# Radix-2 block transforms, a finer order of the work, and a first chunk's decays taken from TensorE

## What was changed

Tokens of a block are held so that even and odd ones stand in slices of their own (slice 2h+e holds tokens of half h and parity e). A transform is then half as many matmuls for the even tokens and half for the odd ones over half of the frequencies; the sum of both gives the lower half of the spectrum, the difference the upper. The inverse folds the accumulated halves first. The even half is copied from PSUM by ScalarE, and the sum and difference are taken on VectorE. The pick factor moves from the filter's spectrum to the filter. The first chunk's decays are spread by a matmul of ones with a diagonal, not read back from DRAM, and its part of the carried state, zero, is left out. Positions are given in eighths of a slot, one for each piece and block; the filter's transforms, the turns of later input blocks and other pieces get new places. ScalarE loads its function tables by hand, one for exp and log together. The table G and the inverse's are half as large, and G is loaded earlier.

```diff
-        GI = rows[:, :].rearrange("p (h q r s n) -> p h q r s n", h=2, q=2, r=2, s=S)
+        GI = rows[:, 0:4 * NH * P].rearrange("p (g r s n) -> p g r s n", g=2, r=2, s=S)
...
-        G = sb("G", [P, S, 2, 2, 2, P])
+        G = sb("G", [P, 2, 2, 2, 2, P])
...
-        def at(c, half, lag, last_lag):
-
-            return [i for i in range(NBK)
-                    if 2 * (c - CPB * (i + 1)) + half == (last_lag if i == NBK - 1 else lag)]
+        STEP, LAST_SLOT = 8, 29 * 8
+        PE_STATE = 2
+        PE_SCAN = 0
...
+        PE_FILTER = (17, 19, 22, 23, 24, 26, 36, 39)
+        PE_FFN = (92, 118, 159, 194)
...
+        PE_DFT0 = (112, 141, 192, 223)
+        PE_DFT1 = (116, 159, 195, 224)
...
+        DVE_FFN = (102, 120, 155, 180)
...
+        DVE_CONV0 = (134, 159, 184, 210)
+        DVE_CONV1 = (135, 159, 194, 213)
...
+            def first_decays():
+
+                dve.wait_ge(ld_masks, 16)
+                dve.wait_ge(daz_ready, 1)
+                dve.tensor_tensor(DIAG, IDENT4.rearrange("p (h t) -> p h t", t=P),
+                                  DAZ[:, 0, :].unsqueeze(2).broadcast_to((P, NH, P)), ALU.mult).then_inc(diag_ready, 1)
...
+            def block_spectrum(i):
+
+                dve.wait_ge(s1_even, i + 1)
+                dve.wait_ge(s1_psum, 2 * (i + 1))
+                order.add(dve.tensor_tensor(ZS[:, 0], ZS[:, 1], DFT_B[1], ALU.add))
+                acc_done['z'] = order.value
+                dve.tensor_tensor(ZS[:, 1], ZS[:, 1], DFT_B[1], ALU.subtract).then_inc(s1_taken, 1)
...
+            def fold():
+
+                dve.wait_ge(dve_order, max(acc_done[0], acc_done[1]))
+                dve.tensor_tensor(FOLD[:, 0], ACC[:, 0], ACC[:, 1], ALU.add).then_inc(acc_ready, 1)
+                dve.tensor_tensor(FOLD[:, 1], ACC[:, 0], ACC[:, 1], ALU.subtract).then_inc(acc_ready, 1)
...
-            def filter_spectrum(n):
-
-                i, h = divmod(n, 2)
-                act.wait_ge(f3_psum, n + 1)
-                act.activation(VF[:, i, h].rearrange("p r n -> p (r n)"), F3_B[n % PART][:, :],
-                               ACT.Copy, scale=PICK[:, 0, i:i + 1]).then_inc(v_spec, 1)
+            def block_even(i):
+
+                act.wait_ge(s1_psum, 2 * i + 1)
+                if i >= 1:
+                    act.wait_ge(zs_read, i)
+                act.activation(ZS[:, 1], DFT_B[0], ACT.Copy).then_inc(s1_even, 1)
...
+            def spread_decays():
+
+                need(ones_ready, 6)
+                need(diag_ready, 2)
+                pe.matmul(DAR_B[:, :], ONES[:, :], DIAG.rearrange("p h t -> p (h t)"), start=True, stop=True)\
+                    .then_inc(dar_psum, 1)
...
-            def block_dft(i):
-                if i == 0:
-                    pe.wait_ge(xn_ready, PAIRS)
-                    pe.wait_ge(z_silu, PAIRS)
+            def block_dft(i, e):
+                (bank0_read, bank1_read)[e]()
+                sent["dft%d" % e] += 1
                 for h in range(2):
-                    if i >= 1:
-                        pe.wait_ge(s1_taken, 2 * (i - 1) + h + 1)
-                    for s in range(S):
-                        pe.wait_ge(n3_ready, S * i + s + 1)
-                        for q in range(2):
-                            for r in range(2):
-                                mm = pe.matmul(DFT_B[h][:, r, q * P:(q + 1) * P], G[:, s, h, q, r, :], N3[:, s, :],
-                                               start=(s + q + r == 0), stop=(s + q + r == S + 1))
-                    mm.then_inc(s1_psum, 1)
+                    need(n3_ready, S * i + 2 * e + h + 1)
+                    for g in range(2):
+                        for r in range(2):
+                            mm = pe.matmul(DFT_B[e][:, r, g * P:(g + 1) * P], G[:, e, h, g, r, :], N3[:, 2 * h + e, :],
+                                           start=(h + g + r == 0), stop=(h + g + r == 3))
+                mm.then_inc(s1_psum, 1)
...
-            for h in range(2):
-                pe.wait_ge(acc_ready, h + 1)
+            for e in range(2):
+                pe.wait_ge(acc_ready, e + 1)
                 for u in range(2):
-                    for s in range(HALF):
-                        o = s * D
-                        for q in range(2):
-                            for r in range(2):
-                                mm = pe.matmul(INV_B[u][:, o:o + D], GI[:, h, q, r, u * HALF + s, :],
-                                               ACC[:, h, r, q * D:(q + 1) * D],
-                                               start=(h + s + q + r == 0), stop=(h + s + q + r == 4))
-                    if h == 1:
+                    for g in range(2):
+                        for r in range(2):
+                            mm = pe.matmul(INV_B[u][:, e * D:(e + 1) * D], GI[:, g, r, 2 * u + e, :],
+                                           FOLD[:, e, r, g * D:(g + 1) * D],
+                                           start=(e + g + r == 0), stop=(e + g + r == 3))
+                    if e == 1:
                         mm.then_inc(inv_psum, 1)
```

More of the change, by code:

```diff
@@ new lines, in build @@
+        PE_UP1 = (66, 103, 123, 184)
+        PE_DOWN0 = (63, 104, 123, 187)
+        PE_ROWS = (45, 72, 108, 137)
+        PE_WEIGHT = 59
+        ACT_XN = -8
+        ACT_BN = -9
+        ACT_SQ = 22
+        ACT_SX = -12
+        ACT_RAW = -29
+        ACT_SZ = -10
+        ACT_SBC = -19
+        ACT_GROUP = (10, 11, 11)
+        ACT_GELU = (7, 9, 10, 10)
+        ACT_WEIGHT = 58
+        ACT_TURN = (56, 95, 126, 176)
+        ACT_N3 = (113, 139, 186, 208)
+        ACT_HAT = (74, 110, 138, 185)
@@ new lines, in build @@
+        ACT_NORM = (55, 91, 123, 165)
+        ACT_UP0 = (59, 98, 126, 178)
+        ACT_UP1 = (70, 105, 131, 181)
+        ACT_MS = (53, 83, 119, 140)
+        ACT_QUANT = (84, 119, 163, 187)
+        DVE_CARRY = 3
+        DVE_COLLECT = 3
+        DVE_DECAYS = -12
+        DVE_CTE = -6
+        DVE_GATED = 5
+        DVE_WEIGH = -9
+        DVE_CONVX = -27
+        DVE_GROUP = (6, 9, 15)
+        DVE_MOMENTS = 1
+        POOL_ROOT = 9
+        DVE_INNORM = 1
+        DVE_ROWS = (1, 3, 2)
+        PE_UN = (3, 4, 4)
@@ new lines, in build @@
+        DVE_MLP = (71, 107, 139, 170)
+        POOL_IN = -6
+        POOL_BIAS = (17, 60, 79, 109)
+        POOL_PAIRS = (129, 131, 184)
+        POOL_GATE = (44, 84, 119, 135)
+        POOL_NORM = (45, 86, 122, 164)
+        POOL_MLP = (64, 106, 131, 167)
+        POOL_LN3 = (106, 149, 195, 212)
+        POOL_FFN = (74, 110, 139, 185)
+        POOL_ROOT2 = (101, 113, 151, 196)
+        POOL_QUANT = (84, 121, 163, 202)
+        DVE_VF = (21, 31, 37, 39)
+        ACT_FEVEN = (16, 20, 29, 41)
+        ACT_EVEN = (116, 168, 201, 220)
@@ L285, in blocks_of, with chunk, pair, due @@
+        def chunk(t, first, c0):
+            c, r = divmod(t - first, STEP)
+            return [c] if r == 0 and c0 <= c < C else []
+        def pair(t, first, j0):
+            j, r = divmod(t - first, 2 * STEP)
+            return [j] if r == 0 and j0 <= j < PAIRS else []
+        def due(t, table):
+            return [i for i, s in enumerate(table) if s == t]
         def blocks_of(a):
@@ L354, in _ @@
                 sp.wait_ge(rows_stored, 16 * (g + 1))
-                for c in range(c0, c1):
+                for c in range(max(c0, 1), c1):
                     read_rows(c)
@@ L492, in _ @@
                 .then_inc(wbc_ready, 1)
-            input_root(1, 1, NBK)
             inputs(0)
[L497 to L517, removed]
+            for t in range(LAST_SLOT):
+                if t == POOL_ROOT:
+                    input_root(1, 1, NBK)
+                for i in due(t, POOL_BIAS):
+                    add_bias(i)
+                for i in due(t, POOL_PAIRS):
+                    filter_pair(i)
+                for j in pair(t, POOL_IN, 1):
+                    inputs(j)
+                for i in due(t, POOL_GATE):
+                    gate_root(i)
+                for i in due(t, POOL_NORM):
+                    h_root(i)
+                for i in due(t, POOL_MLP):
+                    mlp_residual(i)
+                for i in due(t, POOL_LN3):
+                    ffn_root(i)
+                for i in due(t, POOL_FFN):
+                    ffn_residual(i, X1, x1_ready, i + 1)
+                for i in due(t, POOL_ROOT2):
+                    mlp_root(i)
+                for i in due(t, POOL_QUANT):
+                    quantised(i)
             ffn_residual(LAST, XSEL[:, :, :], x3_ready, 2)
@@ L881, in convolve @@
[L881 to L891 removed]
+                    dve.wait_ge(dve_order, max(first, acc_done[h]))
@@ L912, in _ @@
             dve.wait_ge(ld_skip, 16 * N_SKIP)
-            for c in range(SLOTS):
-                j = c // 2
-                turn = c % 2 == 0 and j + 2 < PAIRS
-                if c < C:
+            for t in range(LAST_SLOT):
+                for c in chunk(t, DVE_CARRY, 0):
                     carry(c)
+                for c in chunk(t, DVE_COLLECT, 0):
```

(201 more changed lines are left out.)

566 lines of the change are left out of this document (269 added, 297 removed).

## What the kernel has to compute

```python
x = x + attn_a(layernorm(x))   # Mamba2 (scan over tokens), then rmsnorm and MLP
x = x + ffn(layernorm(x))      # fp6 block quantisation of rows and weight, then a matmul
x = x + attn_b(layernorm(x))   # below
x = x + ffn(layernorm(x))

# Mamba2, per head: dA = exp(dt * A), dt = softplus(dt + dt_bias)
h = dA_t[..., None, None] * h + dtx_t[..., None] * B_t[:, None, None, :]
y = jnp.einsum('bhpn,bn->bhp', h, C_t)

# attn_b: x is (2, 2048, 128), L = 2048
h = gelu(pos_emb @ W1 + b1); filt = h @ W2 + b2
x_fft, f_fft = rfft(x, n=2 * L, axis=1), rfft(filt, n=2 * L, axis=1)
out = irfft(x_fft * f_fft, n=2 * L, axis=1)[:, :L]
```

## Baseline

| | us |
|---|---|
| executions timed | 306.1 and 326.16, median 316.13 |
| profiled execution | 304.43 |
| its span, slowest core | 302.5 (cores 293.6 to 302.5) |
| TensorE matmul busy | 234.7 (78%) |
| VectorE busy | 184.4 (61%) |
| ScalarE busy | 110.6 (37%) |
| GpSimd busy | 84.6 (28%) |
| granted TensorE clock, slowest core | 0.884 of full |

### One profiled run, no edit

The page is one execution under the profiler, slowest core; times in us unless marked ns, Lnnn a source line. Parts: engine busy times, 40 slices in busy tenths (PEclk is TensorE's granted clock), DMA queues, the critical chain, the costliest instruction groups (busy, mean ns, idle before and its releaser), DMA issues.

```text
span 302.5 us, 4663 instructions; the slowest of 8 cores (293.6 to 302.5 us)
## 1 busy us (share of the span) xinstructions
PE 234.7 (78%) x1573; PEld 200.8 (66%) x1573; DVE 184.4 (61%) x539; ACT 110.6 (37%) x274; POOL 84.6 (28%) x87
## 2 busy tenths in 40 slices
PE   0657799879469969999729999899876994919924
PEld 0445567567348749898617799899676884919923
DVE  2374958349984969434926846380938749753394
ACT  1364565692404584421403721252605253020011
POOL 7042030041402184001080740118071634020022
PEclk9997787979959999997977999799995998977865
DMA  5826981091402112100000000008000000000001
GB/s 116 193 56 102 210 224 66 11 204 37 82 26 52 52 54 52 26 29 4 17 0 0 0 2 2 0 3 277 3 0 0 0 3 0 2 0 0 2 1 35
DMA packets 11671, 14.71 MB, mean 49 GB/s; under 512 B 3456, under 2 KB 7744, under 8 KB 11328
## 3 DMA queue, kind: packets, MB, share of 16 engines
q1 hardware_dynamic: 10464, 14.33, 19.3%
q10 hardware_dynamic: 1184, 0.08, 0.3%
HBM read 14.08 MB, written 0.33 MB: 48 GB/s over the span
## 4 chain that ended last, share of the span: by engine, by line
PE 42%; issue 28%; POOL 11%; DVE 7%; ACT 6%; DMA 4%; ACTq 1%; DVEq 0%; POOLq 0%
PE bank L1496 9%; PE bank L1360 5%; DMA CBC<-in_L_attn_a_conv_b_dram 4%; PE bank L1317 4%; PE bank L1601 3%; PE bank L1446 3%; PE bank L1456 2%; PE bank L1325 2%; POOL WX L403 2%; POOL rs L418 2%; PE bank L1344 2%; POOL X L482 1%; PE bank L1399 1%; PE bank L1401 1%; PE bank L1262 1%
## 5 line engine op out<-in xcount | busy, mean ns | idle before, releaser
L1496 PE MATMUL bank<-reg,G 128*128 128x128 f32 x256 | 35.6, 310 | 15.0 <-ACT reg L1121 15.0
L1496 PEld LDWEIGHTS bank<-reg,G 128*128 128x128 f32 x256 | 35.0, 225 | 15.5 <-issue 15.5
L1360 PE MATMUL bank<-FILT,G 128*128 128x128 f32 x256 | 30.1, 276 | 0.0
L1360 PEld LDWEIGHTS bank<-FILT,G 128*128 128x128 f32 x256 | 29.4, 192 | 0.3 <-issue 0.2
L723 DVE TENSOR_TENSOR HS<-HD_,bank 64x256 f32<-64x256 f32 x16 | 6.6, 412 | 32.8 <-PE bank L1401 32.1
L403 POOL TENSOR_TENSOR WX<-XN,DWT 128x512 f32<-128x512 f32 x8 | 12.0, 1496 | 49.2 <-ACT XN L1052 49.2
L689 DVE TENSOR_TENSOR_SCAN ES<-rows,MK 128x512 f32<-128x512 f32 x16 | 19.3, 1209 | 6.7 <-DMA rows<-decay_rows 6.7
L1399 PE MATMUL bank<-MT,XDT 128*64 128x128 f32 x128 | 21.5, 305 | 1.0 <-issue 1.0
L418 POOL TENSOR_TENSOR rs<-var,NEGH 128x4 f32<-128x4 f32 x9 | 10.9, 1210 | 36.0 <-DVE flags L792 35.1
L1317 PE MATMUL bank<-UT,WBC 128*128 128x256 f32 x64 | 20.2, 469 | 0.0
L633 DVE SCALAR_TENSOR_TENSOR XC<-XR,CW,XC 128x256 f32<-128x256 f32 x48 | 20.0, 480 | 0.0
(11 more groups left out here) (173 smaller groups left out, 521.5 us busy)
## 6 DMA issues: line engine op xcount, KB each, us to landing
rows<-decay_rows SPq DMA_DIRECT2D x16, 256.0 KB, 5.2
rows<-decay_rows SPq DMA_DIRECT2D x16, 128.0 KB, 4.1
G<-in_dft_dram SPq DMA_DIRECT2D x1, 2048.0 KB, 12.7
rows<-in_idft_dram SPq DMA_DIRECT2D x1, 2048.0 KB, 9.0
X<-in_tokens_dram SPq DMA_DIRECT2D x4, 256.0 KB, 11.0
reg<-in_pos_dram SPq DMA_DIRECT2D x1, 512.0 KB, 7.4
W<-in_L_attn_a_mlp_w_dram SPq DMA_DIRECT2D x2, 256.0 KB, 5.4
WI<-in_L_attn_a_W_in_dram SPq DMA_DIRECT2D x1, 322.0 KB, 6.4
```

The costliest lines, as they stand in the source:

```text
L1360: mm = pe.matmul(F3_B[k][:, o:o + P], G[:, s, h, q, r, :], FILT[:, i, s, :], start=(s == 0), stop=(s == S - 1))
L1496: mm = pe.matmul(DFT_B[h][:, r, q * P:(q + 1) * P], G[:, s, h, q, r, :], N3[:, s, :], start=(s + q + r == 0), stop=(s + q + r == S + 1))
```

## Timing with the edit

The edit saved 13.8% of the run time.

| | before | after |
|---|---|---|
| median, us | 303.67 (10 executions) | 262.06 (11, 260.46 to 263.58) |
| ratio | | 0.8623, 95% interval 0.8591 to 0.8655 |
| span of the slowest core, us | 302.5 | 259.9 |
| TensorE matmul / VectorE busy, us | 234.7 / 184.4 | 195.1 / 202.4 |

What follows compares the result with a forecast made beforehand. TensorE was taken to bound the middle, dependencies both ends. Gains of 19 (middle), 1.6 and 4.5 (tail, third block) and 3 (head) sum to 28 us off 304.4, about 276, rounded up to 277 us, range 264 to 294.

Steps and rivals of the forecast that it cites:

- four fifths of that, 19 us: Middle: share of the 23.5 us of leaving matmul counted as gain, since TensorE is not full throughout and VectorE adds sums.
- a new order that fits imperfectly: Whole kernel: reason for rounding the forecast up from about 276 to 277 us; no gain of its own.
- The 23.5 us of matmul: Middle: matmul time said to leave, 15 us of filter transforms plus 8.5 of the first two blocks' forward transforms.
- The tail: Last forward transform and inverse: halving saves 9.1 us, exposed sum, difference, products and fold cost about 7.5, so 1.6 remain.
- the third block's: Third block's forward transform, 9.03 us on the chain, halves too: 4.5 us gained.
- The head: Start of the kernel: scans' 6.7 us wait for decay rows goes, inputs' turns move behind first chunks; 3 us gained.
- The rival: In-order engines wait behind each other, extra VectorE work lengthens the end: about 307 us; chances 0.07 within 2%, 0.04 slower.

## Afterwards

### Why the prediction was wrong

It said 277 us, between 264 and 294; the kernel takes 262.1 us, a little below the range. The direction was right, the gain was 41.6 us where 28 were forecast. The main cause of the gain is the new order of the work together with the halved transforms. In the middle of the kernel, from the first to the last chunk's gated product, TensorE stood still for 23.3 us before, and stands still for 5.1 us after (here and below the middle is given at the median of the eight cores). Only so does the halving pay in full. By runs: with the new order and all matmuls put back, 285.6 us; with the old order and half of the transforms' matmuls left out, 292.6 us; both changes, 262.1 us; neither, 304.6 us beside the first two runs and 303.7 beside the changed kernel. The halving is worth 12 us in the old order and 23.5 us in the new one.

**The step that failed: the new order was put at nothing.** The prediction called the middle nearly full of matmuls, let 23.5 us of them leave and counted four fifths of that, 19 us, as the gain; the new places were a risk alone, "a new order that fits imperfectly". The middle gave 32.6 us (35.8 by the slowest cores). The new order with all matmuls put back makes it 19.0 us shorter, and TensorE's time without matmuls there falls by just as much, from 23.3 to 4.0 us. The halving then takes off another 13.6. That 19.0 equals the figure of the forecast is chance: it is another term. In the old order the halving gives 6.5 us of the middle, since TensorE is busy for 16.1 us less but stands still for 32.6 us in place of 23.3; over the whole kernel its waits before the turn of the quantised rows grow from 13.6 to 24.3 us.

Why it was overlooked: the prediction took one stretch, 160 to 180 us with TensorE busy 19.53 of 20, for the middle. Over 44 to 212 us TensorE was busy 144.8 of 168 us, with stretches of 13.46 and 12.27 of 20 that were left aside. The filter's transforms, for which the stretch was named, are only 3.7 us of it.

The 23.5 us of matmul were mis-sized too. Only one of the four forward transforms ran in the middle before (7.3 us), so 17.5 us left: 30.1 - 15.8 for the filter and 7.3 - 4.1 forward, by the groups of both stretches. Four fifths of that would be 14 us, close to the 13.6 that the halving brings once the new order has taken the waits out.

**How order works here.** Each engine runs its list in order, and a matmul that waits holds up the ready ones behind it. With the pieces of the blocks back at their old lags and nothing else changed, the kernel took 291.8 us, 29.7 more, about what the old order took with half of the matmuls left out. TensorE stood for 10.1 us before the first block's turn of quantised rows (their transposition, a few matmuls that wait for GpSimd), its granted clock at 0.50. With only this turn, for each of the first three blocks, put five eighths of a slot later in the lists of TensorE and ScalarE, the middle went from 146.0 to 136.7 us, as short as the 137.1 of the changed kernel, and the kernel's median from 291.8 to 286.1. Of these 9.3 us, 7.6 are time in which TensorE no longer stands still. The rest is shorter matmul time and other small parts; the granted clock of the middle was 0.93 in place of 0.91, but this was not tried alone. The Trainium skill, page "PSUM — Partial Sum Buffer", section "Engine vs sequencer instructions", says that the other engines' queues are strictly first in, first out and that matmuls start and end in program order; the run with the turn moved behaves so.

**The tail, said to give 1.6 us at the last transforms and 4.5 for the third block's.** The mechanism was right: sum, difference, products and fold, which hid under matmuls, are exposed, 8.1 us by TensorE's wait where 7.5 were counted. The stretch on the chain from the last forward transform through the inverse went from 18.2 to 19.7 us, so it lost 1.5 instead of gaining 1.6: TensorE has a lower clock there (0.57 in the last forward transform and 0.63 in the inverse, where it had 0.75 and 0.81), and the halved transforms took 6.5 and 6.0 us, not the half of 9.65 and 8.55. Ahead of it the tail gained more than forecast: from the last gated product to the start of the last forward transform 59.0 us before and 44.3 after. Part of this is work that the new order moved into the middle: of the 64 matmul records of the MLP's first product, 32 ran in the tail before and 16 after, 7.9 and 3.7 us. All in all the tail gave 11.2 us where 6.1 were forecast. Old places alone put 20 us back into it. There 32 of these records are in the tail again (8.8 us), and TensorE waits 19.0 us before the forward transforms in place of 11.6 and 13.1 before the turns of quantised rows in place of 10.1; what each piece costs was not tried apart.

**The head, said to give 3 us.** It gave none: the first gated product came at 40.2 us before and 43.2 after (median of the cores). With the first chunk's decays read from DRAM again, cores 0 to 5 took 256.5 to 258.8 us in the profiled execution, where they take 257.0 to 259.9 in the changed kernel. The wait of 6.7 us for decay rows, from which the 3 us were taken, was not what held the first chunk: without the round trip the first scan starts at 20.6 us in place of 24.2 (core 0), but the step behind it then waits for ScalarE and starts at 25.3 in place of 25.5. What makes the head longer was not tried. In the chain of the slowest core, moments and normalisation of later input blocks stand in VectorE's list between the second chunk's decays and the first chunk's next step (L803):

```profile
33.24 1.15 DVE ES L784
35.02 1.65 DVE ST L661 x8
37.81 2.28 POOL rstd L511
41.43 0.59 DVE CTE L803
```

The rival, that the new places would put in-order engines behind each other and end at 307 us, did not come; its mechanism is real, since old places cost 29.7 us in the new kernel.

### What to carry to other kernels

Read how full an engine is over the whole stretch and not in its fullest window, and count the waits of its in-order list as something that a new order can give back. Halving the work of an engine that parks, that is, stands still before work that is not ready, gives only part of it back until the consumer is put behind its producer's real finish; here two changes worth 12 us (half of the matmuls alone) and 19 us (all else alone) made 41.6 together. Compare stages over all cores: the slowest core of one run and that of another can differ by several us in a stage for reasons of their own. A shorter wait on a list of idle times, such as that for the decay rows, is worth nothing unless it ends last at its consumer.

### What was not expected of the hardware

- A park of TensorE is followed by slower matmuls: after 10.1 us without work, the granted clock was 0.50, and still 0.82 on average over the next 10 us, when it was busy for 9.74. This second price is small beside the first: with the turns of the quantised rows moved later, 7.6 of the 9.3 us gained in the middle were time without matmuls.
- Half as many matmuls at the end of the kernel, fed by VectorE in between, are not half the time: 6.47 us for 32 records against 9.65 for 64, and 6.0 for 32 against 8.5 for 64, at clocks of 0.57 and 0.63 where it was 0.75 and 0.81 before.
- A full middle leaves little slack: delaying the weight's quantisation, seen first as one wait of 2.8 to 3.1 us on TensorE, made the middle 4.5 to 7.3 us longer on the four cores compared, and the kernel about 6 us.
